# Transposing the next tile's mean rows before the second half of a Mamba tile instead of after it

**Trace summary.** How to read it: one execution, slowest core, us unless ns; L and a number is a source line. 1 busy time by engine, 2 the same in 40 slices (tenths; PEclk the granted TensorE clock), 3 DMA queues, 4 the chain that set the end, 5 groups by cost and what they waited for, 6 DMA issues and landing times.

```text
span 7755.2 us, 59155 instructions; the slowest of 8 cores (7635.1 to 7755.2 us)
## 1 busy us (share of the span) xinstructions
PE 6658.7 (86%) x19875; PEld 4079.6 (53%) x19875; DVE 1238.8 (16%) x2957; ACT 813.8 (10%) x1410; POOL 749.2 (10%) x1412
## 2 busy tenths in 40 slices
PE   7989888898898888888888898888888888888897
PEld 5455464554645546455554655546555464554554
DVE  1111111111111111111112120111101112012111
ACT  1011010110101101011010110101001010010101
POOL 0010110101101011010100101001010010100101
PEclk8777788777877878878788787877887778777787
DMA  3423324233242332424334243242432424324232
GB/s 113 154 69 119 125 76 158 76 117 124 76 147 89 120 124 80 162 69 136 120 95 149 60 154 110 95 136 71 157 98 93 136 68 160 98 93 132 74 128 84
DMA packets 214642, 861.67 MB, mean 111 GB/s; under 512 B 37067, under 2 KB 37963, under 8 KB 181453
## 3 DMA queue, kind: packets, MB, share of 16 engines
q1 hardware_dynamic: 122190, 438.38, 17.9%
q0 software_dynamic: 92160, 419.52, 16.9%
HBM read 840.71 MB, written 16.78 MB: 111 GB/s over the span
## 4 chain that ended last, share of the span: by engine, by line
PE 73%; DMA 12%; DVE 7%; issue 4%; ACT 2%; DVEq 1%; POOL 0%; ACTq 0%; SPq 0%; POOLq 0%
PE PS L625 12%; PE PS L524 11%; DMA woB<-wo 8%; PE PS L559 7%; PE PS L487 5%; PE PS L492 5%; PE PS L751 4%; PE PS L735 3%; DMA v1B<-v 3%; PE PS L707 2%; PE PS L593 2%; PE PS L507 2%; PE PS L589 2%; PE PS L703 2%; PE PS L739 2%
## 5 line engine op out<-in xcount | busy, mean ns | idle before, releaser
L559 PE MATMUL PS<-woB,x1tm 128*128 128x512 f32 x2048 | 979.7, 620 | 162.6 <-DMA woB<-wo 160.1
L625 PE MATMUL PS<-uT,wzB 128*128 128x256 f32 x4096 | 1027.9, 415 | 0.0
L625 PEld LDWEIGHTS PS<-uT,wzB 128*128 128x128 f32 x4096 | 849.2, 210 | 167.3 <-issue 32.8
L524 PE MATMUL PS<-wxB,uT 128*128 128x512 f32 x2048 | 923.0, 612 | 3.1 <-DMA wxB<-wx 3.1
L559 PEld LDWEIGHTS PS<-woB,x1tm 128*128 128x128 f32 x2048 | 370.9, 194 | 757.1 <-issue 755.4
L524 PEld LDWEIGHTS PS<-wxB,uT 128*128 128x128 f32 x2048 | 398.6, 196 | 516.7 <-issue 515.0
L245 POOL DMA_DIRECT2D wxB<-wx x256 | 135.5, 529 | 4481.3 <-PE PS L524 4467.9
L751 PE MATMUL PS<-Hs,u2B 128*128 128x256 f32 x2048 | 532.2, 384 | 7.7 <-ACT Hs L743 7.5
L487 PE MATMUL PS<-MTT,xsT 128*128 128x128 f32 x1024 | 405.4, 500 | 81.4 <-DVE xsT L538 81.4
L751 PEld LDWEIGHTS PS<-Hs,u2B 128*128 128x128 f32 x2048 | 391.0, 192 | 73.7 <-issue 20.9
L492 PE MATMUL PS<-MTvT,hS 64*128 64x128 f32 x1024 | 406.0, 499 | 0.0
(11 more groups left out here) (122 smaller groups left out, 5104.1 us busy)
## 6 DMA issues: line engine op xcount, KB each, us to landing
wxB<-wx POOLq DMA_DIRECT2D x256, 1024.0 KB, 5.2
woB<-wo SPq DMA_DIRECT2D x512, 512.0 KB, 4.5
wzB<-wz SPq DMA_DIRECT2D x256, 512.0 KB, 3.6
v1B<-v POOLq DMA_DIRECT2D x512, 128.0 KB, 2.4
u2B<-u POOLq DMA_DIRECT2D x512, 128.0 KB, 2.4
u1B<-u POOLq DMA_DIRECT2D x128, 128.0 KB, 2.3
xT<-x SPq DMA_DIRECT2D x16, 1024.0 KB, 5.0
out<-rT SPq DMA_DIRECT2D x32, 512.0 KB, 2.6
```

Of the source, the lines that this page charges most:

```text
L524: pe(lambda e, k=k, c=c, n4=n4, buf=buf: e.matmul(ps(2048 + n4 * 512, 512), uT[:, k, c * 128:(c + 1) * 128], wxB[:, buf, n4 * 512:(n4 + 1) ...
L559: pe(lambda e, k=k, n2=n2, buf=buf: e.matmul(ps(1024 + n2 * 512, 512), gT_slice(k), woB[:, buf, n2 * 512:(n2 + 1) * 512], start=(k == 0), ...
L625: pe(lambda e, ft=ft, k=k, buf=buf, bank=bank: e.matmul(ps(bank * 512, 256), wzB[:, buf, k, :], uT[:, k, :], start=(k == 0), stop=(k == 7) ...
```

**Old kernel.**

| what | value |
|---|---|
| time, median of 2 runs | 8206.3 us (8079.03 to 8333.57) |
| the profiled execution's own time | 7756.8 us |
| its span on core 0, the slowest | 7755.2 us |
| spans of the 8 cores | 7635.1 to 7755.2 us |
| mean granted TensorE clock, die 0 / die 1 | 0.804 / 0.808 |
| TensorE busy | 6658.7 us (86%) |
| VectorE busy | 1238.8 us (16%) |
| ScalarE busy | 813.8 us (10%) |
| TensorE's share of the chain that ended last | 73% |
| DMA's / VectorE's share of that chain | 12% / 7% |

**Reference program.**

```python
def _layer_norm(x, gamma, beta):
    mu = jnp.mean(x, axis=-1, keepdims=True)
    xc = x - mu
    var = jnp.mean(xc * xc, axis=-1, keepdims=True)
    return xc * jax.lax.rsqrt(var + EPS) * gamma + beta

# x: (8, 4096, 1024), one layer
normed = _layer_norm(x, ln_gamma, ln_beta)
out = _mamba2(normed, ...)          # W_in 1024 -> 4232, scan over tokens, gate, W_out 2048 -> 1024
x = _layernorm(x + (x + out))       # second layer norm
H = gelu((x @ U1) @ V1 + b1)        # low rank, 256, to 4096
x = _layernorm(x + (H @ U2) @ V2 + b2)
```

**Patch.** For each tile but the last, the two `negmr_row` calls for the next tile's first layer norm, each a TensorE transpose and a VectorE copy, are issued right after the two `dg_build` calls, between `outproj_chunk` of chunk 0 and `xs_mms` of chunk 1. They were issued after the output projection of chunk 1, just before the two `negmr_row` calls of the second layer norm. The number of instructions of each kind is unchanged.

```diff
             ln_rstd(RSTD1 + 2 * npar, NEGM1 + 2 * npar)
             for cc in range(NCH):
                 dg_build(npar * 2 + cc, RSTD1 + 2 * npar + cc)
+            for cc in range(NCH):
+                negmr_row(NEGM1 + 2 * npar + cc, R1ROW + (npar * 2 + cc) * 128)
         ve(lambda e: e.reduce_sum(statT[:, SSUM:SSUM + 1], rT[:, 0, :],
                                   axis=AX.X), rd=[rT], wr=[statT])
...
         ln_rstd(RSTD2, NEGM2)
         for c in range(NCH):
             dg_build(4 + c, RSTD2 + c)
-        if j + 1 < n_tiles:
-            for cc in range(NCH):
-                negmr_row(NEGM1 + 2 * npar + cc, R1ROW + (npar * 2 + cc) * 128)
         for c in range(NCH):
             negmr_row(NEGM2 + c, R2ROW + c * 128)
```

**Outcome.** Run time went up by 4.4%.

The changed kernel takes 8526.5 us (median of 11 runs), the kernel before 8189.1 us in the same comparison (median of 10). The ratio is 1.044, with a 95% interval of 1.031 to 1.057: slower. By that measure the changed kernel stands at 8027 us (15 dies) against 7740 us (17 dies of the kernel before), a ratio of 1.037.

What follows compares the result with a forecast made beforehand. TensorE was taken to set the pace where the change acts. A late start of 23.5 us less 1.8 us gives 326 us in 15 tiles; with 30 us for the clock, +355 us on 8206 us: 8560 us, range 8380 to 8700 us.

Steps and rivals of the forecast that it cites:

- The wait: Between chunk 0's output projection and chunk 1's x projection: TensorE idles about 21.9 us; the projection starts some 23.5 us late.
- The tile's end: At the end of each tile two transposes go away, saving 2 x 0.9 = 1.8 us.
- The lower clock after the pause: Chunk 1's x projection starts at the lower clock for a few microseconds: estimated 2 us a tile, 30 us in all.
- The opposite outcome: Both scan stages at clock 1.00, not 0.53, give back 360 us: about 8205 us; within 2% 4%, faster 1%.
- The sum: Over 15 tiles: 21.7 us each, 326 us, plus 2 us each for the clock, 30 us; together +355 us.

**Why the prediction was right.**

The forecast was 8560 us, +355 us or a ratio of 1.043; measured were 8526.5 us and a ratio of 1.044 (1.031 to 1.057). That the absolute time came within 34 us is in part luck, since single runs of the changed kernel spread from 8050 to 8737 us. The forecast difference is borne out better by the tiles: from the start of one x projection of chunk 0 to the next, with less than 1 us at a granted clock of 0.81, a tile is 22.9 us longer (498.3 against 475.4 us), 344 us in 15 tiles. The main cause of the outcome is the wait that the change creates: two transposes stand ahead of the x projection in TensorE's program order, and their input, the next tile's negative mean, is finished by VectorE only 22 us after the output projection ends. TensorE idled 608.6 us in wait for a mean against 279.2 us before, that is 22 us more in each of 15 tiles. With the transposes left at the new place, but the statistics taken before the output projection, so that the mean is ready, the kernel took 7772 us against 7748 us for the kernel before, a ratio of 1.003; with the transposes moved behind the x projection it was 7749 us, 1.000.

- **The wait.** The prediction read it off two rows of the kernel before: the output projection ended at 4152.0 us, the mean was written at 4173.9 us, and nothing in between depended on the x projection, so 21.9 us. In the changed kernel the added wait is 22.0 us a tile (153.9 us in seven tiles). The x projection was forecast 23.5 us late; from the output projection's bias matmuls to the x projection it is 24.97 us in one tile, where it was 1.91 us, so 23.1 us late, and the median over all tiles is 23.5 us. The Trainium skill says on its page "TensorE: Matmul & The Clock Gate", section "Step-by-step: what each phase is for", that only weight loads are pulled ahead and the matmuls stay in program order. The trace agrees: a whole x projection whose operands were ready stood behind a transpose of 0.37 us for 21.87 us.
- **That the wait is the price, in proportion.** With the statistics taken ahead of 11.9 us of scan preparation, and the transposes left in place, the added wait halved (151 us over the span where it had been 329 us), and the loss went from 22.9 us to 11.1 us a tile.
- **The tile's end.** Two transposes less, forecast as 1.8 us a tile from their spacing of 0.90 us. The two that stayed are 0.95 us apart; the saving has the forecast size by the trace, but is too small to be told in any of the times.
- **The lower clock after the pause.** Estimated at 2 us a tile. In one tile the granted clock is 0.51 in the pause and 0.61 in the first 6 us behind it, where it was 1.00 before. The x projection takes 29.9 us in place of 28.1 us, and 27.9 us when 44 unread matmuls keep TensorE busy until the first transpose: about 2 us. The Trainium skill's page "TensorE: Matmul & The Clock Gate", section "What's actually happening", gives the two levels as 1.2 GHz for an idle and 2.4 GHz for a busy array; the rows agree, with 0.51 against 1.00. With 20.87 us of unread matmuls in each pause the granted clock there was 1.00 and a tile still took 497.0 us where it had been 498.3 us, so only this small term hangs on the clock.
- **The opposite outcome.** The prediction's way to no loss was that idling buys a higher clock in the two scan stages. It did not: in the changed kernel the scan of chunk 1 takes 25.7 us on core 3, as before (25.7 us), at a granted clock of 0.50 in both.
- **The sum.** +23.5 - 1.8 + 1.9 = 23.6 us from the parts, forecast 23.7 us, measured 22.9 us (give or take 1.2 us); on cores 2 and 3 alone it was 21.5 and 21.3 us over seven tiles. What makes the small difference was not tried. Spans of whole dies, chosen by a mean clock of 0.787 or more, differ by less, 8027 against 7740 us. That is on the low side: the pause at 0.51 itself lowers the mean clock (0.796 over the same tiles, where it was 0.808), so one cut does not choose alike in both kernels.

**What to carry to other kernels.**

Moving a small operation of the engine that sets the pace to an earlier place in its program order is free only where its input is ready at the new place. Read from the trace when the last input is written and when the engine arrives at the new place; the difference, times the number of trips, is the price, and a long, ready stage behind it doesn't help. A filler that keeps the engine busy in the wait gives back only what the restart costs. To hoist such an operation, hoist its producer with it (here into 35 us in which VectorE idled), or put it into a pause that the engine has anyway.

**What the runs showed that I had not expected.**

Single stages run at a granted clock between the two levels 0.50 and 1.00, also where the mean over the span is ordinary. In the kernel with the transposes behind the x projection, core 7, one x projection of chunk 0 took 33.7 us from its start to its bias matmuls, and the next, of chunk 1, 28.7 us, 0.45 us of it a wait for weights. The windows inside the two, in which the granted clock is 0.81 and 1.00:

```profile
677.00:706.00 29.00, 29.00 (x56) 12.24 (x55) 0.00 (x0) 0.00 (x0) 3.71 (x7) 0.81 0.74 228
786.00:814.00 28.00, 27.46 (x63) 11.75 (x64) 15.48 (x44) 5.23 (x9) 3.70 (x7) 1.00 0.72 242
```

28.2 / 33.7 = 0.84, so the stage roughly scales with that clock. In the profile of the kernel before, cores 2, 3, 6 and 7 spent no time at 0.81, while core 7 of the changed kernel spent 2971 of its 8448 us there. The Trainium skill's page "TensorE: Matmul & The Clock Gate", section "Seeing it yourself", tells of a limiter that holds a die at 13/16 of the clock when three or more of its cores run dense matmuls, which is 0.81. The figure agrees; but all runs here had eight busy cores, and still 111 of 120 x projections of chunk 1 in the kernel before spent no more than 0.1 us at 0.81. No run varied the number of cores, so whether that is the cause stays open. With 5 us in one stage of one tile it can hide a change like this one, so single tiles must be compared at equal granted clock.

The other surprise is how little the pause's clock cost, and how short a pause brings it on. Doubling the matmul time at the restart sounds grave, but it lasts a few microseconds in a tile of 475 us, about 2 us against 22 us of plain waiting. It also came behind two idle stretches of 1.1 and 0.68 us, in the kernel with 24 filler matmuls, so removing the long wait does not always remove it.
